# A graph network on one core: each group's in-list joined from two loads of compacted records, and in-degrees counted once in the preparation

**Trace summary.** The page is one execution under the profiler, slowest core; times in us unless marked ns, Lnnn a source line. Parts: engine busy times, 40 slices in busy tenths (PEclk is TensorE's granted clock), DMA queues, the critical chain, the costliest instruction groups (busy, mean ns, idle before and its releaser), DMA issues. The chain is left out here.

```text
span 3673.5 us, 93376 instructions
## 1 busy us (share of the span) xinstructions
PE 2948.5 (80%) x19557; PEld 1889.6 (51%) x19557; DVE 3293.7 (90%) x13569; ACT 2409.8 (66%) x5752; POOL 2186.8 (60%) x2359
## 2 busy tenths in 40 slices
PE   0355458888888888888886699999999999999998
PEld 0122136666666666666664355555555555555554
DVE  8866569999999999999996799999999999999998
ACT  2000059999999899999996366666666666666665
POOL 0377635554555455455553677777777777777774
PEclk8665579999999999999998799999999999999999
DMA  1000047776666676676664577777776777777775
GB/s 53 1 1 1 7 71 129 131 133 126 134 130 130 124 134 130 124 131 133 133 132 107 135 184 182 182 183 180 182 181 181 181 182 182 183 182 182 181 183 134
DMA packets 626187, 493.55 MB, mean 134 GB/s; under 512 B 330800, under 2 KB 599600, under 8 KB 625680
## 3 DMA queue, kind: packets, MB, share of 16 engines
q1 hardware_dynamic: 568016, 386.66, 42.1%
q0 software_dynamic: 57792, 102.97, 17.3%
HBM read 331.99 MB, written 157.29 MB: 133 GB/s over the span
## 5 line engine op out<-in xcount | busy, mean ns | idle before, releaser
L2569 POOL DMA_INDIRECT s_rows<-h_dram,s_idx x1044 | 992.4, 951 | 292.6 <-issue 242.5
L2161 POOL TENSOR_TENSOR m_q_rows<-m_x1s,m_h1s 128x384 f32<-128x384 f32 x261 | 260.6, 999 | 604.9 <-ACT m_h1s L2219 543.6
L2689 PE MATMUL sp_g<-s_wb,s_hT 128*128 128x512 f16 x2349 | 609.1, 379 | 0.0
L2702 PE MATMUL sp_g<-s_proj,s_onehot 128*128 128x384 f16 x3132 | 594.1, 326 | 0.0
L2153 POOL DMA_INDIRECT m_xg<-in_x_dram,m_idx x522 | 498.1, 954 | 153.3 <-issue 99.7
L2605 ACT ACTIVATE s_proj<-sp_p,s_share 128x384 f16<-128x384 f32 (+1 forms) x522 | 298.0, 571 | 230.6 <-PE sp_p L2677 229.7
L2677 PE MATMUL sp_p<-s_wq,s_dT 128*128 128x384 f16 x1566 | 344.3, 329 | 95.4 <-DVE s_proj L2813 94.3
L2702 PEld LDWEIGHTS sp_g<-s_proj,s_onehot 128*128 128x128 f16 x3132 | 306.3, 98 | 172.0
L2616 ACT ACTIVATE s_ru<-sp_g,s_unscale 128x768 f32<-128x768 f32 x261 | 235.0, 901 | 190.0 <-PE sp_g L2702 190.0
L729 POOL DMA_INDIRECT lists_src<-p_ent,p_pos x240 | 233.6, 974 | 185.2 <-issue 181.2
L2183 ACT ACTIVATE m_h<-m_x,m_nm,m_rs 128x128 f32<-128x128 f32 x783 | 325.7, 479 | 0.2 <-DVE m_nm L2350 0.2
(11 more groups left out here) (282 smaller groups left out, 7807.9 us busy)
## 6 DMA issues: line engine op xcount, KB each, us to landing
m_x<-in_x_dram SPq DMA_DIRECT2D x261, 192.0 KB
h_dram<-m_h1s SPq DMA_DIRECT2D x261, 192.0 KB
q_dram<-m_q_rows SPq DMA_DIRECT2D x261, 192.0 KB
s_h_rows<-h_dram SPq DMA_DIRECT2D x261, 192.0 KB
s_q_rows<-q_dram SPq DMA_DIRECT2D x261, 192.0 KB
out_dram<-s_out_rows SPq DMA_DIRECT2D x261, 192.0 KB
s_erow<-lists_dst SPq DMA_DIRECT2D x261, 128.0 KB
s_erow<-lists_src SPq DMA_DIRECT2D x261, 128.0 KB
```

Source lines behind the costliest of these rows:

```text
L2161: G_.tensor_tensor(q_rows[:, st.slot(4), :], x1s[:, st.slot(4), :], h1s[:, st.slot(4), :], ALU.add).then_inc(S["q"], 1)
L2569: G_.indirect_dma_start(out=rows[:, s4, q, :], out_offset=None, in_=h1_dram[0:G * GROUP, :], in_offset=bass.IndirectOffsetOnAxis(ap=idx[:, ...
L2689: T.matmul(bank[:, t, :], hT[:, st.slot(4), of, t * P:(t + 1) * P], wb[:, w, :], start=(q == 0), stop=False, skip_group_check=True)
L2702: mm = T.matmul(ps_g[s2][:, t, 0:H3], onehot[:, st.slot(4), k, t * P:(t + 1) * P], proj[:, s2, k, w, :], start=False, stop=(k == 1 and w = ...
```

**Old kernel.**

| what | value |
|---|---|
| time, median of 3 | 3710.95 us |
| span of the profiled execution | 3673.5 us |
| VectorE (DVE) busy | 3293.7 us, 90% |
| TensorE (PE) busy | 2948.5 us, 80% |
| ScalarE (ACT) busy | 2409.8 us, 66% |
| GpSimd (POOL) busy | 2186.8 us, 60% |
| granted TensorE clock, mean | 0.937 |
| moved by DMA | 493.55 MB, 134 GB/s |

**Task.**

```python
h = relu(layernorm(x))                                  # layer 0
feat = concat([h[dst], h[src] - h[dst]])
messages = relu(feat @ W1 + b1) @ W2 + b2
x = x + segment_max(messages, dst)                      # 0 where a node has no edge

h = relu(layernorm(x))                                  # layer 1
a_in  = segment_mean((h @ W_in.T + b_in)[src], dst)
a_out = segment_mean((h @ W_out.T + b_out)[dst], src)
x = x + gru_cell(concat([a_in, a_out]), h, w_ih, w_hh, b_ih, b_hh)
```

**Modification.** Each partition of the preparation holds a run of 992 edges. The edges that are no self-loops were already moved to the front of their partition; now both ends move with these bits: whether the edge is the last of its destination, whether a longer run of edges goes on before it, and the in-degree. The in-degree comes from two scans, one forward and one backward, over the destinations with 136 neighbours on either side. The first 512 kept edges of every partition become records of five 32-bit words (source row, destination row, two places, and 1/(64 x degree)) in `in_runs`, zero past the end, and a row of run starts in `in_past`. A group's in-list lies in at most two partitions, so the first layer loads 128 records from each of two offsets, joins them with one bitwise OR, and makes the resets of the running maximum with one matmul over two partitions. It stores the joined list. The second layer loads rows, place and share of the in-list from there; only the out-list is still spread and counted.

```diff
     stepf_dram = nc.dram_tensor("stepf_dram", (4, TMAX), F32, kind="Internal").ap()
 
     rows_dram = [nc.dram_tensor(f"rows_{by}", (G * P, 2), I32, kind="Internal").ap() for by in ("dst", "src")]
-    edges_dram = nc.dram_tensor("edges_dram", (P * COLS, 4), F32, kind="Internal").ap()
+    in_lists = nc.dram_tensor("in_lists", (G * P, FIELDS), I32, kind="Internal").ap()
+    in_runs = nc.dram_tensor("in_runs", ((P + 2) * RUN, FIELDS), I32, kind="Internal").ap()
+    in_past = nc.dram_tensor("in_past", ((P + 2) * RUN,), BF16, kind="Internal").ap()
     q_dram = nc.dram_tensor("q_dram", ((G + 1) * GROUP, D), F32, kind="Internal").ap()
     x1_dram = nc.dram_tensor("x1_dram", ((G + 1) * GROUP, D), F32, kind="Internal").ap()
...
-            sp.wait_ge(s_edges, 5)
-            sp.dma_start(edges_dram.rearrange("(p c) f -> p c f", p=P), edge[:, :, :]).then_inc(s_out, 16)
+            sp.dma_start(in_runs[P * RUN:(P + 2) * RUN, :].rearrange("(p c) f -> p (c f)", p=2), no_runs[:, :]).then_inc(s_out, 16)
+            sp.dma_start(in_past[P * RUN:(P + 2) * RUN].rearrange("(p c) -> p c", p=2), no_pasts[:, :]).then_inc(s_out, 16)
             sp.wait_ge(s_trips, 1)
             trips = sp.value_load(kept_i[0:1, 1:2], min_val=1, max_val=MAX_TRIPS)
+            sp.wait_ge(s_runs, 1)
+            sp.dma_start(in_runs[0:P * RUN, :].rearrange("(p c) f -> p (c f)", p=P),
+                         runs[:, :, :].rearrange("p c f -> p (c f)").bitcast(I32)).then_inc(s_out, 16)
+            sp.dma_start(in_past[0:P * RUN].rearrange("(p c) -> p c", p=P), pasts[:, :]).then_inc(s_out, 16)
             for h in range(RING):
                 sp.wait_ge(s_scat[h], trips * (PART * 16))
...
+            link(V.tensor_copy(wide[:, :], wide_i[:, :]))
+
+            def near(by):
...
-            v.wait_ge(s_const, 15)
-            groups_of(df[:, :])
-            link(V.tensor_copy(quot_i[:, :], quot[:, :]))
-            link(V.tensor_scalar(part_i[:, :], quot_i[:, :], 1, 16, ALU.bitwise_and, ALU.logical_shift_left))
-            link(V.tensor_tensor(over[:, :], iota_e[:, :], df[:, :], ALU.subtract))
-            link(V.tensor_tensor(over[:, :], over[:, :], part_i[:, :], ALU.add))
-            link(V.scalar_tensor_tensor(out=edge[:, :, 0], in0=flag[:, :], scalar=FAR, in1=over[:, :], op0=ALU.mult, op1=ALU.add))
-            V.tensor_scalar(high_i[:, :], cur[:, 0, :], 8, None, ALU.arith_shift_right).then_inc(s_field, 1)
-            V.tensor_scalar(low_i[:, :], cur[:, 0, :], 255, None, ALU.bitwise_and).then_inc(s_field, 1)
-            V.tensor_scalar(loc_1[:, :], loc[:, :], 1.0, None, ALU.add).then_inc(s_field, 1)
-            link(V.tensor_tensor(viol[:, :], near[:, 1, :], df[:, :], ALU.not_equal))
-            link(V.tensor_tensor(viol[:, :], viol[:, :], out_f[:, :], ALU.mult))
-            v.wait_ge(s_field, 3)
-            V.tensor_tensor(last[:, :], loc_1[:, :], viol[:, :], ALU.mult).then_inc(s_field, 1)
-            v.wait_ge(s_field, 4)
-            link(V.tensor_tensor(viol[:, :], near[:, 2, :], df[:, :], ALU.not_equal))
-            V.tensor_tensor(past[:, :], viol[:, :], out_f[:, :], ALU.mult).then_inc(s_field, 1)
-
+            v.wait_ge(s_const, 13)
+            groups_of(df)
             link(V.scalar_tensor_tensor(out=over[:, :], in0=flag[:, :], scalar=FAR, in1=quot[:, :], op0=ALU.mult, op1=ALU.add))
             link(V.tensor_scalar(span_g[:, :], iota_s[:, :], quot[:, 0:1], None, ALU.add))
             for j in range(SPAN):
@@ -867,13 +877,37 @@
             link(V.tensor_reduce(red[:, 6:7], in_n[:, :], AX, ALU.max))
             link(V.tensor_tensor_scan(out=in_cum[:, :], data0=ones_c[:, 0:G], data1=in_n[:, :], initial=0.0, op0=ALU.mult, op1=ALU.add))
             link(V.tensor_tensor(in_first[:, :], in_cum[:, :], in_n[:, :], ALU.subtract))
-            link(V.scalar_tensor_tensor(out=first_rank[:, :], in0=apart_g[:, :, :].rearrange("p a b -> p (a b)")[:, 0:G], scalar=APART,
-                                        in1=in_first[:, :], op0=ALU.mult, op1=ALU.add))
-            link(V.tensor_tensor(first_edge[:, :], in_first[:, :], start_g[:, :], ALU.add))
-
-            v.wait_ge(s_field, 5)
+            v.wait_ge(s_start, 1)
+            link(V.tensor_copy(start[:, 0:1], sum_ps[:, 2:3]))
+            link(V.tensor_tensor(start[:, 1:2], start[:, 0:1], kept[:, 0:1], ALU.add))
+            link(V.tensor_scalar(before_g[:, 0, :], in_first[:, :], start[:, 1:2], None, ALU.is_ge))
+            link(V.tensor_scalar(before_g[:, 1, :], in_first[:, :], start[:, 1:2], kept[:, 0:1], ALU.is_ge, ALU.mult))
+            V.tensor_scalar(before_g[:, 2, :], in_first[:, :], start[:, 0:1], kept[:, 0:1], ALU.is_ge, ALU.mult).then_inc(s_before, 1)
+
+            link(V.tensor_tensor_scan(out=nth[:, :], data0=same[:, 0:WIDTH], data1=ones_c[:, :], initial=0.0, op0=ALU.mult, op1=ALU.add))
+            link(V.tensor_tensor(nth_last[:, :], nth[:, :], same[:, 1:WIDTH + 1], ALU.mult))
+            link(V.tensor_tensor(nth_last[:, :], nth[:, :], nth_last[:, :], ALU.subtract))
+            link(V.tensor_tensor_scan(out=length[:, ::-1], data0=same[:, WIDTH:0:-1], data1=nth_last[:, ::-1], initial=0.0,
+                                      op0=ALU.mult, op1=ALU.add))
+            link(V.tensor_tensor(last[:, :], near(2), df, ALU.not_equal))
+            link(V.tensor_tensor(past[:, :], near(-1), df, ALU.not_equal))
+            link(V.scalar_tensor_tensor(out=last[:, :], in0=past[:, :], scalar=2.0, in1=last[:, :], op0=ALU.mult, op1=ALU.add))
+            link(V.scalar_tensor_tensor(out=bits_i[:, :], in0=length[:, HALO:HALO + COLS], scalar=4.0, in1=last[:, :], op0=ALU.mult, op1=ALU.add))
+            link(V.tensor_scalar(bits_i[:, :], bits_i[:, :], KEY_BITS, None, ALU.logical_shift_left))
+            link(V.tensor_scalar(cur[:, 1, :], cur[:, 1, :], KEY, None, ALU.bitwise_and))
+            link(V.tensor_tensor(cur[:, 1, :], cur[:, 1, :], bits_i[:, :], ALU.bitwise_or))
+
+            v.wait_ge(s_at, 1)
+            for k in range(3):
+                link(V.tensor_copy(at_f[:, k, :], at_ps[k][:, 0:G]))
+            link(V.scalar_tensor_tensor(out=before_g[:, 0, :], in0=at_f[:, 0, :], scalar=float(RUN), in1=in_first[:, :], op0=ALU.mult, op1=ALU.add))
+            link(V.tensor_tensor(run_at[:, 0, :], before_g[:, 0, :], at_f[:, 1, :], ALU.subtract))
+            link(V.tensor_tensor(before_g[:, 1, :], at_f[:, 2, :], in_first[:, :], ALU.subtract))
+            link(V.tensor_scalar(before_g[:, 1, :], before_g[:, 1, :], float(P), float(-RUN), ALU.min, ALU.add))
+            link(V.scalar_tensor_tensor(out=run_at[:, 1, :], in0=at_f[:, 0, :], scalar=float(RUN), in1=before_g[:, 1, :], op0=ALU.mult, op1=ALU.subtract))
...
+            words = runs[:, :, :].bitcast(I32)
+            link(V.tensor_scalar(kept_run[:, :], iota_c[:, 0:RUN], kept[:, 0:1], None, ALU.is_lt))
+            link(V.tensor_scalar(run_bits[:, :], cur[:, 1, 0:RUN], KEY_BITS, None, ALU.arith_shift_right))
+            link(V.tensor_scalar(run_last[:, :], run_bits[:, :], 1, None, ALU.bitwise_and))
+            link(V.tensor_scalar(run_past[:, :], run_bits[:, :], 1, 1, ALU.arith_shift_right, ALU.bitwise_and))
+            link(V.tensor_scalar(run_len[:, :], run_bits[:, :], 2, None, ALU.arith_shift_right))
+            link(V.tensor_scalar(run_wide[:, :], run_len[:, :], 1.0, WIDE, ALU.max, ALU.mult))
+            link(V.reciprocal(run_share[:, :], run_wide[:, :]))
+            link(V.tensor_tensor(words[:, :, 0], sf[:, 0:RUN], kept_run[:, :], ALU.mult))
+            link(V.tensor_tensor(words[:, :, 1], to_i[:, 0:RUN], kept_run[:, :], ALU.mult))
+            link(V.scalar_tensor_tensor(out=runs[:, :, 2], in0=to_i[:, 0:RUN], scalar=1.0, in1=kept_run[:, :], op0=ALU.add, op1=ALU.mult))
+            link(V.tensor_tensor(runs[:, :, 3], runs[:, :, 2], run_last[:, :], ALU.mult))
+            link(V.tensor_tensor(runs[:, :, 4], run_share[:, :], kept_run[:, :], ALU.mult))
+            V.tensor_tensor(pasts[:, :], run_past[:, :], kept_run[:, :], ALU.mult).then_inc(s_runs, 1)
...
-        win = sb("win", [P, UN, SPREAD, 4])
-        oneh = sb("oneh", [P, 2, SPREAD, P], F16)
-        lst = sb("lst", [P, UN, 4], F16)
+        win = sb("win", [P, UN, 2, FIELDS], I32)
+        starts = sb("starts", [2, UN, P], BF16)
+        lst = sb("lst", [P, UN, FIELDS], I32)
         reset = sb("reset", [P, UN, P])
-        idx = sb("idx", [P, 4, 2], I32)
...
                 def edges_in(st):
-                    e0 = sp.value_load(first_edge[0:1, bass.ds(st.t, 1)], min_val=0, max_val=P * COLS - SPREAD * P)
+                    after(sp, "lst", st, back=4)
+                    sp.sem_inc(S["go"], 1)
                     after(sp, "sorted", st, back=4)
-                    sp.dma_start(win[:, st.slot(UN), :, :].rearrange("p c f -> p (c f)"),
-                                 edges_dram[bass.ds(e0, SPREAD * P), :].rearrange("(p c) f -> p (c f)", c=SPREAD)).then_inc(d_win[st.slot(4)], 16)
+                    for k in range(2):
```

(155 more changed lines are left out.)

118 lines of the change are left out of this document (58 added, 60 removed).

**Effect.** The edit cost 4.3% of the run time.

The changed kernel took 3865.7 us, median of four runs (3862.91 to 3867.86), against 3708.69 us for the kernel before on the same chip: 1.0427 times as long, with a 95% interval of 1.0412 to 1.0441. That is 4.3% slower. The spans of the two profiles lie 188 us apart, the timed runs 157 us: the span of before, 3673.5 us, is as short as the times on those other chips, so the losses read from the two traces are some 30 us larger than the timed one.

The account below looks back on a forecast made before the run. The prediction took VectorE to bound the first loop before and ScalarE after, and a TensorE, sigmoid, VectorE, projections cycle the second. 3711 - 117 - 65 + 17 = 3546 us; it predicted 3548 us, 8 times in 10 between 3500 and 3620.

Parts of the forecast that it names:

- ScalarE becomes the limit: First loop: with VectorE relieved, ScalarE limits; a group falls from 5.71 to about 5.26 us, 117 us gained over 261 groups.
- VectorE's own need: First loop: four slot one-hots and two row-number operations leave VectorE, two small ones return; about a microsecond less.
- ScalarE's wait for the averages: First loop: ScalarE's idling for VectorE's second averages, 32.3 us in 140 groups, was taken to be gone.
- The price of the other side: First loop: SyncE issuing eight transfers instead of six, 0.75 us each, gives 6.0 us per group, 3804 us; slower 0.05.
- The second loop, 65 us gained by one count of degrees: Second loop: one of two degree counts goes, 0.31 us; 0.25 us per group taken, as other work comes nearly as late.
- The preparation, 17 us lost: Preparation, serial on VectorE at 0.85 us per instruction: 42 new instructions against 19 removed, about 17 us lost.

**Why the prediction was wrong.**

The main cause of the 4.3%: in the first loop the change turned SyncE's queue, which issues the loop's plain loads and stores, into the limit. Each of the 261 groups now asks it for eight transfers and two register reads, where it was six and one, and the queue needs 6.5 us for them, where a group had taken 5.68 us. The queue has hardly a gap left (it was occupied 781 of 800 us), so the load of x, which it issues behind the new window loads, comes late, and VectorE stands idle 1.3 us per group for it. Taking one of the two register reads away, with every transfer left in place, brought a group from 6.50 to 5.69 us; taking away the two loads of 256 bytes alone, to 5.67; moving the load of x to ScalarE's queue, with nothing left out, to 5.99. Giving the same work to the queue of the kernel before (one more read and two more loads of 256 bytes per group), and changing nothing else, made it 7.8% slower, 6.72 us per group instead of 5.68.

The steps of the prediction, one by one:

- **"ScalarE becomes the limit" of the first loop, 117 us gained.** This step failed, in two ways. First, it ranked VectorE, ScalarE and TensorE by their busy time and left SyncE's queue, whose time none of the busy shares counts, out of its sum. That sum was there to make from the trace of the kernel before. In 1000 to 1800 us the queue was occupied 668 of 800 us, 4.77 us per group of 5.7. Two issues follow one another there at 0.55 us (start, length, instruction), and the register read with its register operations held the queue 0.69 us; two more issues and one more read come to about 6.6 us:

```profile
1406.44 0.35 SPq L2119 DMA_DIRECT2D lists_dst<-m_lst  x1
1406.99 0.35 SPq L2120 DMA_DIRECT2D rows_dst<-m_idx  x1
```

That this estimate comes so near the 6.5 us measured is in part luck: in the changed kernel a read with its operations held the queue 0.90 us, while the issues of the window and of x were shorter (354 and 387 ns on average against 530 and 634). VectorE's own need did fall by about a microsecond as forecast (771 us for 140 groups, 546 for 120), but the loop lost 213 us by the traces instead of gaining 117.

- **Second, ScalarE's wait for the averages was counted as gone once VectorE did less.** It did not shrink with VectorE's load. ScalarE's deviation, then VectorE's scales, shifts, statistics, join and averages, then ScalarE's second deviation form a hand-over in every group, and ScalarE's other work in between is shorter than VectorE's part of it. With one register read and no 256-byte loads, so that SyncE was occupied 579 of 800 us, the loop stayed at 5.67 us, and ScalarE waited 66.0 us in 140 groups for the averages, twice the 31.4 us of before. Putting the statistics and averages ahead of the scales and shifts in VectorE's list as well removed the wait: 5.11 us per group, though that move also freed the shifts of a wait for GpSimd (676 to 165 ns on average), and the two were not separated. So the limit that the prediction named is there, and a little lower than its 5.26 us, but behind two others.
- **The price of the other side.** The prediction named this very danger, eight transfers on SyncE at 0.75 us each, 6.0 us per group and 3804 us, and gave slower a chance of 0.05. The mechanism was right; its size was too small (6.5 us), since the register reads were not in the price at all, and its chance was far too low, since nothing that the prediction drew on had shown the queue to have room.
- **The second loop, 65 us gained by one count of degrees.** Right in kind, somewhat less in size: 51 us, 6.15 to 5.95 us per group. The reason given for not taking all of the count's 0.31 us, that other work comes nearly as late, holds in the chain of waits after, 2804 to 2811 us, where the chain no longer goes through the count but through the tanh and the projection behind it:

```profile
2803.56 0.57 DVE s_pre L2872
...
2804.16 0.04 ACT sp_g L2662
...
2804.68 0.57 ACT s_proj L2647
2805.27 0.63 DVE s_proj L2854
...
2805.95 0.66 PE sp_p L2719 x3
2806.61 1.31 PE sp_g L2744 x8
```

- **The preparation, 17 us lost.** It reached its ranking loop 16 us later (137.2 to 153.2 us). The 23 added instructions at 0.85 us each would have been 20 us, so the 17 came nearer than its own working. Behind that the first loop's fill, from the last rank one-hot to the first new rows, took 12 us more, which was not in the sum; the kernel before with the extra read and loads on SyncE's queue has the same 95 us of fill, the kernels with less on that queue 83 to 87.

The Trainium skill ("DMA: Bandwidth & Descriptors", section "Issuing engines are not separate DMA queues") says that issuing from several engines saves only the issuing queue's time, "which is usually small relative to the DMA itself". The first half agrees with the run that moved the load of x, 0.51 us per group saved; here that small time, eight times over and with two register reads, was the limit, 6.5 us per group.

**What to carry to other kernels.**

Before trading compute for more loads, add up the queue that issues them as if it were an engine: its issues, at the spacing that the timeline shows, and the register reads ahead of dynamic offsets. Its time is in no busy share, and here the sign that it was full was a load that the change had not touched, and that came late. And when work is taken off the fullest engine, look for hand-overs inside one turn that go to another engine and back; here such a hand-over kept its length when VectorE's load fell, and a change in the order of the stages was worth 0.56 us per group where the instructions removed had been worth nothing by themselves.

**What the runs showed of the hardware.**

**A register read took the issuing queue longer when the loop also issued 256-byte loads into one partition.** By tile (duration in ns: shortest, median, longest), the read of the kernel before, one per group:

```profile
L2106 SPq TENSOR_LOAD <-first_edge x261: 263/277/587, 479.8 to 1929.2; - x131
```

of the changed kernel, two per group:

```profile
L2158 SPq TENSOR_LOAD <-run_at x522: 268/489/1010, 495.0 to 2179.0; - x174
```

and of the changed kernel without the loads of run starts, also two per group:

```profile
L2158 SPq TENSOR_LOAD <-run_at x522: 262/272/620, 495.5 to 1944.7; - x174
```

The other kernels agree: medians of 444 to 600 ns with such loads, 268 and 271 ns without. So the two loads of 256 bytes cost more than their own issues: the reads were longer with them. Why was not tried. The Trainium skill ("DMA: Bandwidth & Descriptors", section "Latency and other measured facts") puts the floor of a `tensor_load` at about 600 ns and does not say from which memory; the medians of 272 and 277 ns for the reads from on-chip memory here are below it, and the measurement decides.

**A small VectorE operation waited out a GpSimd addition.** In the kernel with one register read and no 256-byte loads, VectorE's shifts over 128x5 elements ran from 1000 to 1800 us 140 times. 136 of them started inside GpSimd's 1.0 us addition of the carried rows, took 658 ns in the median, and ended within 60 ns of the addition's end; the other four took 165 ns. With the statistics put ahead of the shifts none started inside an addition, and the median was 165 ns. The kernel before shows the same, with 134 of 140 inside an addition and a median of 518 ns. This is a part of the hand-over that held the kernel with one read and no 256-byte loads at 5.67 us per group; what it is worth alone was not tried. The Trainium skill ("SBUF — State Buffer", section "Who interferes with whom") says that a VectorE instruction with two inputs in on-chip memory contends with a GpSimd instruction that reads that memory, over a port pair that is an exclusive lock, and that the order of issue decides which of the two is blocked; the trace agrees, with these 136 that started second and ended with the addition.
